# Causal attention: identity matmuls in the step schedule, an early exponential, and the second chunk's high half moved up

## The edit

It makes three edits to `causal_attention`. First, for every second step the schedule's model compares 0.4 of the time since two steps before with a count of the matmul columns in that time at 2.4 GHz; where the count is smaller, up to four matmuls of the 16-bit identity with 512 columns of `hi` are put ahead of the next event, into that event's own bank, after the wait for it. Six stand ahead of the first turn. Their results are overwritten by the event. Second, ScalarE begins with an exponential of one column, once the loads have landed. Third, ScalarE casts chunk 1's high half after it has copied chunk 2's projections, and no longer after those of chunk 3.

```diff
+        DENSE = 0.4
...
         for S, (i, kt, jp) in enumerate(STEPS):
...
             UPTO.append(len(EVENTS))
+            STEP_AT.append(at_s)
...
+        def dense(S):
+            i, kt, _ = STEPS[S]
+            events = UPTO[S] - (UPTO[S - 2] if S > 1 else UPTO[0])
+            width = 0
+            if S >= LAG:
+                j, vt, _ = STEPS[2 * ((S - LAG) // 2)]
+                width = CH - lo_q(ITEMS[j][0], vt)
+            return (4 * width + CH - lo_q(ITEMS[i][0], kt) + events * CH * 0.2) / 2.4
+
+        FILL = {}
+        for S in range(1, NS, 2):
+            missing = DENSE * (STEP_AT[S] - STEP_AT[max(S - 2, 0)]) - dense(S)
+            if missing > 0 and UPTO[S] < len(EVENTS):
+                FILL[UPTO[S]] = FILL.get(UPTO[S], 0) + min(4, math.ceil(missing / 213))
+        FILL[TURN_OF[0]] = 6
...
+        def keep_streaming(bank, n):
+            for _ in range(n):
+                nc.tensor.matmul(bank, M.identH[:, :], hi[:, 0, 0, :], start=True, stop=True)
+
         def events_pe(pe, a, e):
             for u in range(a, e):
                 what, bank = EVENTS[u][0], bank_of(u)
...
+                keep_streaming(bank, FILL.get(u, 0))
                 if what == "pick":
...
             def _(act):
+                act.wait_ge(w_in, 16 * len(loads))
+                nc.scalar.activation(o[:, 0, 0:1], sixteen[:, 0:1], ACT.Exp)
                 high_act(act, 0)
...
                         raw_act(act, c, m)
                         u = upto
-                high_act(act, 1)
+                        if c == 2 and m == 1:
+                            high_act(act, 1)
                 for S in range(NS):
```

More of the change, by code:

```diff
@@ L5 @@
 import numpy as np
+import math
 F32 = mybir.dt.float32
@@ L1432, in key_tiles @@
             return order
-        STEPS, FIRST, WHOLE = [], [], []
+        STEPS, FIRST, WHOLE, STEP_AT = [], [], [], []
         for i, (c, n) in enumerate(ITEMS):
```

## The computation

```python
h = _rmsnorm(hidden_states, ln1_w)
q = (h @ Wq).reshape(b, s, H, HD)          # H = 16 heads of HD = 8
k = (h @ Wk).reshape(b, s, HKV, HD)        # HKV = 4
v = (h @ Wv).reshape(b, s, HKV, HD)
q, k = _apply_rope(q, cos, sin), _apply_rope(k, cos, sin)
k, v = jnp.repeat(k, 4, axis=2), jnp.repeat(v, 4, axis=2)
scores = jnp.einsum('bhqd,bhkd->bhqk', q, k) / np.sqrt(HD)
scores = jnp.where(causal, scores, finfo.min)
attn = jax.nn.softmax(scores, axis=-1)
ctx = jnp.einsum('bhqk,bhkd->bqhd', attn, v)
attn_out = ctx @ Wo
```

## Where the time went without the edit

| what | value |
|---|---|
| three executions | 2153.55, 2136.35, 2164.28 us (median 2153.55) |
| the profiled execution, its span | 2144.7 us, 2142.6 us |
| TensorE matmul busy | 1883.0 us (88%) |
| VectorE busy | 1647.1 us (77%) |
| ScalarE busy | 1188.2 us (55%) |
| GpSimd busy | 350.8 us (16%) |
| L1666 VectorE, row maxima from full key chunks | 240.7 us, 384 of them |
| L1611 TensorE, scores for the maxima | 197.2 us, 640 of them |
| L1762 ScalarE, exponentials | 272.5 us, 320 of them |

### Its profile

One profiled execution on the slowest core, in us unless ns is written; L12 is line 12 of the kernel. 1 busy time (PEld: TensorE's weight loads), 2 busy tenths in 40 slices (PEclk: granted clock), 3 DMA queues, 4 the chain that ended last, 5 costly groups with the idle time before them and its releaser, 6 DMA issues. The chain is left out here.

```text
span 2142.6 us, 34253 instructions
## 1 busy us (share of the span) xinstructions
PE 1883.0 (88%) x13135; PEld 765.0 (36%) x13135; DVE 1647.1 (77%) x2665; ACT 1188.2 (55%) x1620; POOL 350.8 (16%) x211
## 2 busy tenths in 40 slices
PE   4998354899999999999999999977988889986997
PEld 2666243333333333333333332223322222224665
DVE  6554885898888888988888888876877898863666
ACT  2222114777676776766677676543454677763322
POOL 2000001321322213222132221004200000001110
PEclk8555576999999999999999999997676899985999
DMA  1000001000000000000000000000000000000000
GB/s 53 2 2 2 11 1 41 1 1 1 1 1 1 1 1 1 1 1 1 1 1 1 1 1 1 1 26 28 1 1 1 1 2 1 2 1 17 15 22 27
DMA packets 11000, 14.68 MB, mean 7 GB/s; under 512 B 2016, under 2 KB 8928, under 8 KB 10336
## 3 DMA queue, kind: packets, MB, share of 16 engines
q1 hardware_dynamic: 10848, 12.61, 1.8%
HBM read 11.56 MB, written 1.05 MB: 6 GB/s over the span
## 5 line engine op out<-in xcount | busy, mean ns | idle before, releaser
L1225 DVE TENSOR_TENSOR ca_acc<-ca_acc,ca_prob 128x1024 f32<-128x1024 f32 x480 | 651.2, 1357 | 84.0 <-ACT ca_prob L1178 54.1
L1178 ACT ACTIVATE ca_prob<-ps,ca_shift 128x1024 f32<-128x1024 f32 x512 | 542.5, 1111 | 152.7 <-PE ps L1119 152.5
L1129 PE MATMUL ps<-ca_prob,ca_v 128*64 128x512 f32 x2048 | 496.9, 606 | 0.0
L1762 ACT ACTIVATE gq_prob<-ps 128x1024 f32<-128x1024 f32 (+3 forms) x320 | 272.5, 896 | 148.9 <-PE ps L1733 80.1
L1111 PE MATMUL ps<-ca_qhh,ca_kT 128*128 128x512 f16 x1024 | 271.0, 383 | 20.9 <-ACT ca_prob L1178 15.8
L1666 DVE TENSOR_REDUCE gq_part<-ps 128x1 f32<-128x512 f32 x384 | 240.7, 683 | 41.9 <-PE ps L1611 40.3
L1611 PE MATMUL ps<-gq_k,gq_qall 32*128 32x512 f16 (+3 forms) x640 | 197.2, 401 | 34.9 <-DVE gq_part L1666 22.9
L1129 PEld LDWEIGHTS ps<-ca_prob,ca_v 128*64 128x64 f32 x2048 | 124.6, 136 | 257.0 <-issue 254.8
L1065 POOL TENSOR_TENSOR ca_rnorm<-ca_norm,ca_minus_half 128x16 f32<-128x16 f32 x32 | 115.2, 3602 | 549.6 <-DVE ca_norm L1037 549.6
L1753 PE MATMUL ps<-gq_prob,gq_v 128*32 128x512 f32 (+3 forms) x1280 | 181.0, 644 | 0.3 <-ACT gq_o L1768 0.2
L1119 PE MATMUL ps<-ca_qlo,ca_kT 64*128 64x512 f16 x1024 | 156.8, 385 | 0.0
(11 more groups left out here) (275 smaller groups left out, 2413.5 us busy)
## 6 DMA issues: line engine op xcount, KB each, us to landing
mx_wgu<-in_mx_wgu SPq DMA_DIRECT2D x8, 256.0 KB, 2.5
ca_w<-in_ca_w SPq DMA_DIRECT2D x1, 1536.0 KB, 5.9
la_masks<-in_la_masks SPq DMA_DIRECT2D x1, 1040.0 KB, 5.0
x<-in_x SPq DMA_DIRECT2D x4, 256.0 KB, 3.6
gq_cos<-in_gq_cos SPq DMA_DIRECT2D x1, 1024.0 KB, 5.4
gq_sin<-in_gq_sin SPq DMA_DIRECT2D x1, 1024.0 KB, 7.0
mx_wd<-in_mx_wd SPq DMA_DIRECT2D x8, 128.0 KB, 2.4
out<-x SPq DMA_DIRECT2D x4, 256.0 KB, 2.3
```

The lines of the kernel that those rows point to most:

```text
L1129: last = nc.tensor.matmul(psO[c % 2][j * DH:(j + 1) * DH, :], v[n % 2][:, kt, j * DH:(j + 1) * DH], prob[:, G % HELD, j, :], start=(kt == ...
L1178: nc.scalar.activation(prob[:, G % HELD, :, :], psS[G % 2], ACT.Exp, bias=shift[:, 0:1], scale=1.0 / (K_UP * Q_UP)).then_inc(probs, 1)
L1225: nc.vector.tensor_tensor(a, a, prob[:, G % HELD, :, :], ALU.add).then_inc(added, 1)
L1762: nc.scalar.activation(prob[:, S % HELD, :, a:CH], psS[S % 2][:, :, a:CH], ACT.Exp, scale=SC).then_inc(probs, 1)
```

## A guess before measuring

VectorE's row maxima, which TensorE must keep supplied, were taken as the bound. Direct terms -2.2 - 1 + 1.6 + 2 came near zero; clock gains of 8 and 6 us took about 14 off 2153.55: 2140 us, between 2114 and 2160.

## On the chip

Slower: a run takes 0.83% more time than it did.

The changed kernel took 2167.93 us (median of 20 runs, 2146.77 to 2171.28), the kernel before, beside it, 2146.80 us (20 runs, 2133.99 to 2170.26). The ratio is 1.0083, with a 95% interval of 1.0055 to 1.0110: slower by 0.8%. Every ratio here leaves out the runs more than 1.5% above the fastest run of the same kernel, so it is not the quotient of the two medians. The profiled execution took 2169.43 us with a span of 2167.5 us, 24.9 us more than that of before.

The account below looks back on a forecast made before the run.

Parts of the forecast that it names:

- the six of them ahead of the first turn: Causal attention, before the first turn: six identity matmuls at 0.265 us each add 1.6 us, about all on the path.
- The second term: Elsewhere in causal attention: an estimated 40 added matmuls, some 10 us of TensorE, mostly under waits for VectorE, 2 us seen.
- first fall: First clock drop in the attention, right after VectorE starved 2.23 us; if it goes, some 8 us come back.
- The prediction's own counter-case: Clock falls anyway in the wide steps, matmuls at 1.2 GHz delay the maxima: about 2165 us; no chance of its own.
- the later two: Two later clock falls in the attention's wide, hardly filled steps: half counted as coming back, 6 us.
- The earlier high half: Chunk 1, before the first fall: removes GpSimd's 7.56 us wait, low half some 6 us sooner, closing VectorE's 2.23 us gap.
- The table load: ScalarE's 1.28 us load leaves the first exponentials' path and lands where ScalarE idles; counted as 1 us gained.

## Review

### Why the prediction was wrong

The prediction was 2140 us with a range of 2114 to 2160, a gain of some 14 us on the 2153.55 us known then. The kernel took 2167.93 us, 0.8% more than the kernel before.

**Main cause, and the step that failed.** The kernel became slower because the 79 added identity matmuls, whose results nobody reads, take TensorE's time in stretches where VectorE waits for TensorE. The prediction put the six of them ahead of the first turn (the event that lets the first maxima into the queries) at 1.6 us, and some 40 others at 2 us "seen", the rest of their time hidden under TensorE's waits for VectorE. The second term was mis-sized. The six cost about what was said: VectorE waited 1.36 us behind them. But 73 others were placed, and all 79 together cost 19.6 us, about 0.25 us each.

This cost is read at one clock. From run to run a kernel's time falls by 13.7 us for each 0.01 of mean granted clock; read at 0.875, the kernel before stands at 2145.9 us and the changed one at 2165.5. With the matmuls left out and the two other edits kept, the kernel stands at 2146.2 us there; with the matmuls alone, at 2162.9. Cut to 64 columns the matmuls cost 2.8 us at that clock, at 256 columns 11.2, and twice as many at full width cost 37.6, so the cost goes with their columns and not with their place in the queue. The 2146.80 us of the kernel before lie on its line at a clock of 0.874 (an estimate), beside the median of 0.873 with the change: nearly all of the 21 us between the two medians is the matmuls'.

Why they are not hidden is read from the windows. From 1500 to 1560 us the granted clock was 0.50, TensorE showed 57.7 of 60 us busy, and VectorE only 37.3. 42 of the 79 ran at 1.2 GHz, where a matmul of 512 columns started every 0.43 us and the next maximum waited behind it; 42 x 0.43 is 18 us, an estimate that leaves nothing for those at full clock. Room to hide in was there mostly at the other level: in the kernel before, after its first fall, some 25 of the 33 us that TensorE waited ahead of the scores for the maxima lay at full clock. The prediction's own counter-case, a clock that falls anyway and matmuls at 1.2 GHz that delay the maxima, was put at 2165 us, close to what was measured.

**The clock did not pay them back.** This is the second step that failed. The prediction said that some 8 us come back "if the first fall goes" (its rows give 7.2) and 6 us of the later two. The first fall did not go: the clock halved at about 1490 us in the changed kernel, 1489 before, and 1487 with the matmuls left out. The wait of VectorE that stood ahead of it in the kernel before had shrunk from 2.23 to 0.60 us, so closing it did not keep the clock up. In the two profiled executions the attention spent 229 us at half clock, 196 before. Over many runs the median of the mean clock was 0.873 with the matmuls, beside 0.868 for the kernel before in another comparison; 0.005 is worth 7 us, well under the 19.6. With twice as many matmuls it was 0.890, 0.022 above the kernel before; that is worth 30 us, and they cost 37.6.

The Trainium skill, "TensorE: Matmul & The Clock Gate", section "What's actually happening", says that the throttled state is the default and that activity releases it. The traces agree that there are two levels, 1.00 and 0.50 in windows of one microsecond. They also show TensorE at the lower one for the 60 us in which the profile calls it 96% busy. The Trainium skill, "Trainium Kernel Development and Optimization", section "Performance Expectations", calls matmul busy time a bad metric for how close a kernel is to roofline, since matmuls are pipelined. Here TensorE's busy time is 18.66 of 20 us in a window at 1.00, where VectorE was full, and 18.77 in one at 0.50, where TensorE set the pace: it does not tell the two apart.

**The earlier high half did what was said, and it was worth nothing.** The prediction moved the cast of chunk 1's high half forward to close VectorE's 2.23 us wait for chunk 1's low half, and counted all of it. GpSimd's wait did shrink from 7.56 to 1.98 us. But with the matmuls left out VectorE still waited 1.61 us at that place, and the wait a little before it grew from 0.69 to 1.02 us, both behind a TensorE already at half clock. The two operations that make the shifts and so release the first turn took 0.53 and 0.67 us instead of 0.20 and 0.23, with GpSimd now at work beside them. The second item's maxima went into the queries 57.0 us after the stage's start, 56.7 in the kernel before. At equal clock that kernel and the kernel before differ by 0.3 us.

**The table load** left the first exponentials' path as said and ran at 1455.71 us while ScalarE was idle. The one microsecond counted for it did not show in the time either: the early exponential and the high half together gave those 0.3 us, in the other direction and within the 1.5 us of scatter.

**What stays open.** Why the kernel without the matmuls had a higher clock (0.8775) than the kernel before (0.868) in its comparison, and the one with 64 columns a lower one (0.865), the runs do not show; kernels that differ little in their order differ in mean clock by more than the edit itself moved it. Which activity would have kept the clock up was not found.

### What to carry to other kernels

Work added to keep an engine's clock up is paid at the clock that is there, and in the slow stretches this engine can be the one that the others wait for. Count the part that falls there at half speed and wholly on the path (here 42 x 0.43 = 18 us, against 19.6 measured for all 79), and ask that the rise in mean clock is worth more. Where the clock makes one kernel's runs scatter by up to 36 us, compare kernels at equal mean clock: here that left levels with 1.5 us of scatter. A wait that is closed is worth only what the next releaser allows.

### What the runs showed that was not expected

Time and mean granted clock lie on lines of one slope for all kernels of this study, 13.7 us for 0.01. Since 0.01 of a span of 2150 us is 43 us at half clock, a microsecond at 1.2 GHz cost about 0.3 us of time (an estimate).

Two operations of VectorE on 16 elements in each partition, `tensor_scalar` and `scalar_tensor_tensor`, took 0.20 and 0.23 us while GpSimd waited, and 0.53 and 0.67 us while it multiplied. It holds within the kernel before too: for its second item, with GpSimd multiplying, they took 0.62 and 0.68 us, for the four others, with GpSimd idle, 0.20 and 0.23. The Trainium skill, "SBUF — State Buffer", section "Who interferes with whom", says that a `tensor_scalar` can enter a mode that uses the port pair shared with GpSimd, in which whoever issues first holds the pair for its whole instruction and the other blocks, and that an operation with two inputs in SBUF contends with GpSimd's reads. The traces agree in direction; they do not show which rule held for which operation.
